# Gram kernels of a graph layer from the block triangle of W^T W

**Trace summary.** One profiled execution on the slowest core, in us unless ns is written; L12 is line 12 of the kernel. 1 busy time (PEld: TensorE's weight loads), 2 busy tenths in 40 slices (PEclk: granted clock), 3 DMA queues, 4 the chain that ended last, 5 costly groups with the idle time before them and its releaser, 6 DMA issues.

```text
span 1340.2 us, 21866 instructions
## 1 busy us (share of the span) xinstructions
PE 1246.2 (93%) x6864; PEld 1057.1 (79%) x6864; DVE 995.8 (74%) x2766; ACT 609.8 (46%) x1164; POOL 348.0 (26%) x363
## 2 busy tenths in 40 slices
PE   3779999999999999999999999999999999999995
PEld 2558878788887878888787888878788887878784
DVE  5566787877778787787878778787877878787534
ACT  4333544555354455535445453544545354454322
POOL 3222322321232232123223212322321232232101
PEclk9879999999999999999999999999999999999998
DMA  5000000000100000010000001000000100000000
GB/s 176 16 16 16 17 16 33 31 31 16 47 16 16 31 31 31 16 45 17 16 31 31 31 16 45 18 16 31 31 31 16 42 20 16 31 32 17 0 32 32
DMA packets 20522, 38.74 MB, mean 29 GB/s; under 512 B 1424, under 2 KB 2064, under 8 KB 20496
## 3 DMA queue, kind: packets, MB, share of 16 engines
q1 hardware_dynamic: 20496, 38.41, 7.9%
HBM read 21.63 MB, written 16.78 MB: 29 GB/s over the span
## 4 chain that ended last, share of the span: by engine, by line
PE 77%; DVE 13%; issue 6%; ACT 2%; DMA 1%; SPq 0%; DVEq 0%; POOL 0%; ACTq 0%; POOLq 0%
PE bank L618 24%; PE bank L620 23%; PE bank L619 23%; DVE g_g L1045 3%; PE bank L624 3%; PE bank L675 2%; DVE p_f L967 2%; PE bank L691 1%; DVE p_lo L901 1%; DVE ht_lo L901 1%; DMA x<-w_o_t_dram 1%; DVE k_f L1027 1%; PE bank L760 1%; DVE keep L1081 1%; DVE k_f L1069 1%
## 5 line engine op out<-in xcount | busy, mean ns | idle before, releaser
L274 POOL TENSOR_TENSOR rstd<-var,minus_half 128x2 f32<-128x2 f32 x64 | 47.7, 746 | 485.0 <-DVE var L928 485.0
L618 PE MATMUL bank<-z_hi 128*128 128x256 f32 x512 | 146.4, 286 | 0.0
L619 PE MATMUL bank<-z_lo,z_hi 128*128 128x256 f32 x512 | 145.1, 283 | 0.0
L620 PE MATMUL bank<-z_hi,z_lo 128*128 128x256 f32 x512 | 145.1, 283 | 0.0
L356 ACT ACTIVATE p_hi<-p_f 128x512 fp32r<-128x512 f32 x128 | 80.3, 631 | 130.7 <-DVE p_f L967 130.7
L901 DVE TENSOR_TENSOR z_lo<-bank,z_hi 128x512 fp32r<-128x512 f32 x128 | 85.3, 686 | 69.7 <-ACT z_hi L356 69.7
L298 POOL TENSOR_TENSOR p_sum<-p_sum,p_f 128x512 f32<-128x512 f32 x64 | 111.2, 1737 | 78.1 <-DVE p_f L967 76.4
L618 PE MATMUL bank<-p_hi,ha_hi 128*128 128x512 f32 x256 | 107.5, 420 | 20.3 <-DVE keep L1081 7.1
L356 ACT ACTIVATE z_hi<-bank 128x512 fp32r<-128x512 f32 x128 | 75.1, 587 | 107.9 <-PE bank L620 107.8
L618 PE MATMUL bank<-ht_hi,wl_hi 128*128 128x512 f32 x256 | 105.7, 413 | 15.0 <-DVE ht_lo L901 15.0
L901 DVE TENSOR_TENSOR p_lo<-p_f,p_hi 128x512 fp32r<-128x512 f32 x128 | 106.4, 853 | 4.3 <-ACT p_hi L356 4.3
(11 more groups left out here) (145 smaller groups left out, 3417.1 us busy)
## 6 DMA issues: line engine op xcount, KB each, us to landing
x_in<-x_dram SPq DMA_DIRECT2D x32, 512.0 KB, 3.2
out_dram<-keep SPq DMA_DIRECT2D x32, 512.0 KB, 2.8
keep<-w_v_dram SPq DMA_DIRECT2D x1, 1024.0 KB, 9.8
x<-w_o_t_dram SPq DMA_DIRECT2D x1, 1024.0 KB, 12.0
p_f<-w_lang_t_dram SPq DMA_DIRECT2D x1, 1024.0 KB, 14.1
keep<-w_grav_t_dram SPq DMA_DIRECT2D x1, 1024.0 KB, 5.0
h<-adj_ext_dram SPq DMA_DIRECT2D x1, 258.0 KB, 3.8
adjz<-adj_dram SPq DMA_DIRECT2D x1, 256.0 KB, 5.4
```

What stands on the lines that cost most here:

```text
L274: pool.tensor_tensor(rstd[:, j], var[:, j], minus_half[:], ALU.pow).then_inc(s_rstd[layer], 1)
L618: pe.matmul(o, a_hi, b_hi, start=first, stop=False)
L619: pe.matmul(o, a_hi, b_lo, start=False, stop=False)
L620: return pe.matmul(o, a_lo, b_hi, start=False, stop=last)
```

**Timings so far.**

| what | value |
|---|---|
| median of 3 runs | 1340.8 us (1339.47 to 1341.22) |
| span of the profiled execution | 1340.2 us, within the range of the timed runs |
| TensorE matmul busy | 1246.2 us, 93%, 6864 instructions |
| VectorE busy | 995.8 us, 74% |
| ScalarE busy | 609.8 us, 46% |
| GpSimd busy | 348.0 us, 26% |
| chain that ended last | TensorE 77%, VectorE 13%, issue 6% |
| granted TensorE clock, 100 to 1260 us | 1.00 |

**Task.**

```python
h = relu(layernorm(x)); x = x + L0(h)          # layer one: attention over columns, adj as its weight
h = relu(layernorm(x))                         # layer two, h is 256 x 512 for each of 32 samples
z_l = h @ W_lang.T;  z_g = h @ W_grav.T;  v = h @ W_V.T
zn  = z_l / max(norm(z_l), EPS)
A_l = max(zn @ zn.T, 0) * not_eye              # language kernel
sq  = sum(z_g * z_g)
d2  = max(sq + sq.T - 2 * z_g @ z_g.T, 0)
A_g = exp(-d2 / (2 * sigma * sigma)) * not_eye # gravity kernel
K   = w * rows_sum_to_one(A_l * adj) + (1 - w) * rows_sum_to_one(A_g * adj)
x   = x + (K @ v) @ W_O.T
```

**Change tried.** W^T W = M is symmetric. With T the block triangle of M with halved diagonal blocks, M = T + T^T, and h M h^T is a half h T h^T plus its transpose. The kernel loads the weights untransposed, makes T for both kinds at the start, makes Y from T in place of Z (10 instead of 16 blocks of products a kind), multiplies Y with h, and adds the transposed half.

```diff
-        ZL_BANK = [L1_BANK[j] for j in (0, 1, 0, 1)]
-        KT_BANK = [L1_BANK[j] for j in (2, 3)]
-        V_BANK = [L1_BANK[j] for j in (2, 3, 0, 3)]
-        GL_BANK = [L1_BANK[j] for j in (1, 2)]
-        ZG_BANK = [L1_BANK[j] for j in (3, 0, 1, 2)]
-        GG_BANK = [L1_BANK[j] for j in (0, 1)]
-        ROW_BANK = [L1_BANK[j] for j in (2, 3)]
+        Y_BANK = [L1_BANK[j] for j in (0, 1, 0, 1)]
+        KT_BANK = [L1_BANK[j] for j in (3, 3)]
+        V_BANK = [L1_BANK[j] for j in (2, 0, 1, 0)]
+        G_BANK = [L1_BANK[j] for j in (2, 3)]
+        ROW_BANK = L1_BANK[1]
+        E_SEQ = (3, 2, 1, 0)
...
             def z_block(e, hi, lo, psum, s_z):
                 m = slice(e * 128, (e + 1) * 128)
-                for d in range(NB):
-                    mm = three(psum[:], hi[:, d, m], lo[:, d, m], ht_hi[:, d], ht_lo[:, d], d == 0, d == NB - 1)
+                for d in range(e + 1):
+                    mm = three(psum[:], hi[:, d, m], lo[:, d, m], ht_hi[:, d], ht_lo[:, d], d == 0, d == e)
...
-                pe.wait_ge(*((s_vlo, 4 * i + 2), (s_vlo, 4 * i + 3), (s_glc, 2 * i + 1), (s_glc, 2 * i + 2))[e])
-                z_block(e, wg_hi, wg_lo, ZG_BANK[e], s_zg)
+                pe.wait_ge(*((s_vlo, 4 * i + 2), (s_vlo, 4 * i + 3), (s_zlo, 8 * i + 5), (s_zlo, 8 * i + 6))[j])
+                z_block(E_SEQ[j], tg_hi, tg_lo, Y_BANK[j], s_zg)
...
-                        mm = three(o, z_hi[:, e, m], z_lo[:, e, m], z_hi[:, e, n], z_lo[:, e, n],
+                        mm = three(o, z_hi[:, e, m], z_lo[:, e, m], ht_hi[:, e, n], ht_lo[:, e, n],
                                    e == 0, e == NB - 1)
...
-            def rows_of(i, b):
-                pe.wait_ge(s_rn, 2 * i + b + 1)
-                pe.wait_ge(s_sqg, 4 * i + 2 * b + 2)
-                pe.wait_ge(s_vlo, 4 * i + 4)
-                for t in range(CB):
-                    column_to_row(ROW_BANK[b][:, t * 128:(t + 1) * 128], r_norm[:, b, t:t + 1])
-                    mm = column_to_row(ROW_BANK[b][:, C + t * 128:C + (t + 1) * 128], sq_g[:, b, t:t + 1])
+            def other_half(b, g, s_t):
+                for t in range(CB):
+                    for u in range(CB):
+                        mm = pe.transpose(G_BANK[b][:, t * C + u * 128:t * C + (u + 1) * 128],
+                                          g[:, b, u, t * 128:(t + 1) * 128], ident[:])
+                mm.then_inc(s_t, 1)
+            def rows_of(i):
+                pe.wait_ge(s_rn, 2 * i + 2)
+                pe.wait_ge(s_zlo, 8 * i + 8)
+                for b in range(2):
+                    for t in range(CB):
+                        mm = column_to_row(ROW_BANK[:, b * C + t * 128:b * C + (t + 1) * 128], r_norm[:, b, t:t + 1])
                 mm.then_inc(s_bc, 1)
+            def m_block(d, w_hi, w_lo, s_m):
+                m, n = slice(d * 128, (d + 1) * 128), slice(d * 128, N)
+                for k in range(NB):
+                    mm = three(L1_BANK[d][:, 0:N - d * 128], w_hi[:, k, m], w_lo[:, k, m], w_hi[:, k, n], w_lo[:, k, n],
+                               k == 0, k == NB - 1)
+                mm.then_inc(s_m, 1)
...  TensorE's step
                 if late:
-                    rows_of(i - 1, 0)
+                    other_grav(i - 1, 0)
...
-                    rows_of(i - 1, 1)
-                h2_transpose(i, 1)
+                    other_grav(i - 1, 1)
+                h2_transpose(i, 1, late)
...
+                v_block(i, 0)
                 if late:
                     mix(i - 1, 0, 4 * i + 4, l0)
-                v_block(i, 0, late)
...
                 z_grav(i, 0)
+                other_lang(i, 0)
                 z_grav(i, 1)
+                other_lang(i, 1)
                 z_grav(i, 2)
                 if l0:
                     attend(i, p, 1, 0, late)
...
-                v_block(i, 3, late)
+                v_block(i, 3)
+                rows_of(i)
                 gram_grav(i, 0)
                 gram_grav(i, 1)
...  VectorE's step
                 if l0:
                     ha_take(p, 0, 0)
+                if late:
+                    distances(i - 1, 0)
+                if l0:
                     ha_take(p, 0, 1)
                 ht_low(i, 0)
+                if late:
+                    distances(i - 1, 1)
...
                 guard(i, 1)
+                z_low(i, 1, 0)
                 if l0:
                     ha_low(p, 1, 3)
                     p_low(p, 1, 3)
-                z_low(i, 1, 0, ZG_BANK[0])
-                z_low(i, 1, 1, ZG_BANK[1])
-                z_low(i, 1, 2, ZG_BANK[2])
+                both_lang(i, 0)
+                z_low(i, 1, 1)
+                both_lang(i, 1)
+                z_low(i, 1, 2)
```

More of the change, by code:

```diff
@@ L74, in adjacency_two_layer_kernel @@
         g_g = sb("g_g", [128, 2, CB, C])
-        rows = sb("rows", [128, 2, 2, C])
+        rows = sb("rows", [128, 2, C])
         k_f = sb("k_f", [128, 2, CB, C])
@@ L127, in adjacency_two_layer_kernel @@
         s_wlo = sem("s_wlo")
+        s_ml, s_mg = sem("s_ml"), sem("s_mg")
+        s_tlhi, s_tllo = sem("s_tlhi"), sem("s_tllo")
+        s_tghi, s_tglo = sem("s_tghi"), sem("s_tglo")
         s_ovhi, s_ovlo = sem("s_ovhi"), sem("s_ovlo")
@@ L178, in adjacency_two_layer_kernel @@
         s_dist = sem("s_dist")
-        s_csq = sem("s_csq")
+        s_lt, s_gt = sem("s_lt"), sem("s_gt")
+        s_rl = sem("s_rl")
         s_exp = sem("s_exp")
@@ L280, in weight_low @@
                 src = p_f[:] if k == 2 else keep[:].rearrange("p b t n -> p (b t) n")
-                hi, lo = ((wl_hi, wl_lo), (wg_hi, wg_lo))[k - 2]
-                pool.tensor_tensor(lo[:], src, hi[:].bitcast(fp32), ALU.subtract).then_inc(s_wlo, 1)
+                hi, lo = ((ht_hi, ht_lo), (tg_hi, tg_lo))[k - 2]
+                for d in range(NB):
+                    last = pool.tensor_tensor(lo[:, d], src[:, d], hi[:, d].bitcast(fp32), ALU.subtract)
+                last.then_inc(s_wlo, 1)
             def h_low(p, b):
@@ L300, in mask_scaled @@
             def mask_scaled(i, b):
-                pool.wait_ge(s_rows, 2 * i + b + 1)
+                pool.wait_ge(s_rows, i + 1)
                 for t in range(CB):
-                    last = pool.tensor_tensor(k_f[:, b, t], adjz[:, t], rows[:, b, 0], ALU.mult)
+                    last = pool.tensor_tensor(k_f[:, b, t], adjz[:, t], rows[:, b], ALU.mult)
                 last.then_inc(s_mrn, 1)
@@ L414, in ht_high @@
                 act.wait_ge(s_ht, 4 * i + f + 1)
+                if isinstance(i, int) and i == 0:
+                    act.wait_ge(s_ml, 4)
                 act.wait_ge(s_v, 4 * i)
@@ L432, in v_high, with half_lang, half_grav @@
                 copy(v_hi[:, f], V_BANK[f][:]).then_inc(s_vhi, 1)
-            def gram_copy(i, b, g, psum, s_g, s_copied):
-                act.wait_ge(s_g, 2 * i + b + 1)
+            def half_lang(i, b):
+                act.wait_ge(s_gl, 2 * i + b + 1)
                 act.wait_ge(s_k, 4 * i)
-                copy(g[:, b].rearrange("p t n -> p (t n)"), psum[:]).then_inc(s_copied, 1)
+                copy(g_l[:, b].rearrange("p t n -> p (t n)"), G_BANK[b][:]).then_inc(s_glc, 1)
+            def half_grav(i, b):
+                act.wait_ge(s_gg, 2 * i + b + 1)
+                act.wait_ge(s_sqg, 4 * i + 2 * b + 2)
+                act.wait_ge(s_k, 4 * i)
+                for t in range(CB):
+                    last = act.activation(g_g[:, b, t], G_BANK[b][:, t * C:(t + 1) * C], ACT.Identity,
+                                          bias=less_g[:, b, t:t + 1])
+                last.then_inc(s_ggc, 1)
             def kt_high(i, b):
@@ L442, in kt_high, with row_copy @@
                 copy(kt_hi[:, b].rearrange("p t n -> p (t n)"), KT_BANK[b][:]).then_inc(s_kthi, 1)
-            def row_copy(i, b):
-                act.wait_ge(s_bc, 2 * i + b + 1)
+            def row_copy(i):
+                act.wait_ge(s_bc, i + 1)
                 act.wait_ge(s_mrn, 2 * i)
-                act.wait_ge(s_dist, 2 * i)
-                copy(rows[:, b].rearrange("p t n -> p (t n)"), ROW_BANK[b][:]).then_inc(s_rows, 1)
+                copy(rows[:].rearrange("p b n -> p (b n)"), ROW_BANK[:]).then_inc(s_rows, 1)
             def exponentials(i, b):
                 act.wait_ge(s_dist, 2 * i + b + 1)
-                act.wait_ge(s_csq, 2 * i + b + 1)
-                act.wait_ge(s_gate, 7)
-                for t in range(CB):
-                    act.activation(g_g[:, b, t], g_g[:, b, t], ACT.Exp, scale=sig[:, 4:5],
-                                   bias=c_sq[:, b, t:t + 1]).then_inc(s_exp, 1)
+                act.wait_ge(s_gate, 6)
+                act.activation(g_g[:, b], g_g[:, b], ACT.Exp, scale=sig[:, 3:4]).then_inc(s_exp, 1)
             def k_scaled(i, b):
@@ L478, in wov_high, with tri_high, tl_high, tg_high @@
                 copy(wov_hi[:, d], L1_BANK[d][:]).then_inc(s_ovhi, 1)
+            def tri_high(t_hi, d, s_done):
+                if d + 1 < NB:
```

(201 more changed lines are left out.)

105 lines of the change are left out of this document (50 added, 55 removed).

**Predicted.** TensorE, busy in 93% of the span, was taken to set the end. Net 5.0 us lost over 15 steps gave 1340.8 + 75 - 6 + 4 = 1414 us; predicted 1410 us, range 1365 to 1435.

**After the run.** New time over old: 1.115, so slower.

The changed kernel takes 1496.2 us (median of 4 runs, 1492.0 to 1496.8) against 1341.0 us before: 1.115 times as long, 95% interval 1.114 to 1.117. That is 155 us more, and above the forecast range.

The account below looks back on a forecast made before the run.

Parts of the forecast that it names:

- the pace of the work behind the waits: TensorE after each wait: waits priced by length, matmuls at 0.235 us each, with no term for a slower clock.
- Work removed: TensorE's Z matmuls: 36 of 96 leave each pair, twelve transposes come in; about 107 us less in 16 pairs.
- First wait: Gravity blocks sharing two banks: block 2 waits until VectorE has drained block 0; attention starts 3.1 us later.
- Second wait: rows_of ahead of the gravity Grams waits 4.6 us for GpSimd's second inverse norm; this half loses 2.9 us.
- The language half: Before attention: nine fewer matmuls, at most 2.1 us, but VectorE is loaded there; 1 us gained.
- Start and last step: 48 product matmuls ahead of the loop cost about 4 us; the last step, without layer one, gains about 6 us.
- The way to the other side: VectorE's chains fit TensorE's shorter sequence, both waits vanish, about 1240 us; chance of faster 0.08.

**Why the prediction was right in direction and wrong in size.**

The main cause of the 155 us: two new waits of TensorE in each step, one for the drain of a shared PSUM bank (60.9 us in all) and one for the inverse norms (69.2 us in all), and a TensorE clock at half for some microseconds with every long wait (about 83 us in all). With both waits taken away by moving three calls, the same arithmetic took 1323.0 us instead of 1496.2 us. A third wait of each step, ahead of the first attention, is 36.5 us longer in all than before. Over the span, TensorE's idle time grew by 161.4 us, which these three waits make up, and its busy time fell by only 6.5 us although each pair has 36 products fewer.

- **The step that failed: the pace of the work behind the waits.** The forecast priced each wait by its length and all work at the pace of the kernel before, where the granted clock was 1.00 from 100 to 1260 us; a loss of clock was no term of its sum, and no reason was given. It came to +5.0 us a step. Measured: +10.6 us in the step read, +10.4 us on the mean of 15. Behind the wait for the bank the clock read 0.50 and 0.64 in two windows of 4 us, behind the wait for the inverse norms 0.57, and the 48 unchanged matmuls of the Grams took 7.09 us instead of 5.75. With 678 matmuls of no use put into the three long waits, so that TensorE never stood idle for long, the clock rose from 0.921 to 0.985. The busy time rose by 83 us less than these matmuls are worth, 5.5 us a step, which is about what the forecast lacked. The kernel was 57 us faster, while the releases came as late as ever. The page "TensorE: Matmul & The Clock Gate" of the Trainium skill, section "HAM oscillation — how this bites in real kernels", describes a matmul kernel in which each wait for a transfer makes the engine throttle again, so that the next stretch starts at the low clock; this trace agrees for a wait on another engine, with 0.50 behind the 4.16 us wait.
- **Work removed.** The forecast said 36 of 96 product matmuls a pair leave for 12 more transposes, 107 us in 16 pairs. The changed kernel's busy time does not show it, since it only fell from 1246.2 to 1239.7 us. With both waits gone the busy time was 1174.8 us, 71 us below the kernel before, at a clock still short of full (0.968). So the saving is real, and clock loss had eaten nearly all of it.
- **First wait, the third gravity block for its bank: right.** Forecast: TensorE is there 4.4 us before the subtraction that VectorE makes only behind its second guard is done. Measured: 4.16 us, released by exactly that subtraction. With this drain moved ahead in the queues of ScalarE and VectorE, and nothing else, the kernel took 1421.4 us.
- **Second wait, the row transposes for the second inverse norm: right.** Forecast: a chain of 7.9 us from the reciprocal row, less what TensorE has to do meanwhile, so 4.6 us. Measured: 4.62 us, in 15 steps. The change itself had moved these transposes ahead of the gravity Grams; in the kernel before they stood behind them. With them behind the two Grams again the kernel took 1391.4 us.
- **The language half, forecast 1 us shorter: near by luck.** It came out 0.3 us longer, of which about 1.5 us are the slow clock, so that without it the forecast would have been met. But two of its terms were wrong and cancelled. The forecast counted nine fewer matmuls (2.1 us) ahead of the first attention, and there are 18, 30 language products in place of 48 (4.2 us). It allowed 1.1 us for VectorE's load, and a third wait of 3.13 us stands ahead of the first attention, where it had been 0.5 us. Fewer matmuls only bring TensorE there earlier: VectorE adds the mix to the output 17.1 us after the language blocks begin in the kernel before and 16.8 us after in the changed one. With the V block put back between mix and attention the kernel took 1492.7 us, 3.5 us less, so that moved call is not the reason. That VectorE's queue sets this wait was read from its timeline; no run took load off VectorE.
- **Start and last step.** Forecast: 4 us more ahead of the loop and 6 us less in the last step. Measured: 3.7 us more (98.26 against 94.53 us to the first language block) and 4.6 us less (74.8 against 79.4 us from the last one to the end). The 48 product matmuls counted ahead of the loop are 96 in the kernel, with 320 columns on the mean; the cost was near all the same.
- **The way to the other side** in the forecast was that the waits vanish and about 1240 us remain. With the two waits removed it was 1323 us. There the wait ahead of the first attention is still 36.8 us longer than in the kernel before (43.9 against 7.1 us), the waits for other low parts and sums of VectorE (p_lo, ht_lo, k_f) are 18.5 us longer together, and the clock is 0.968 against 0.986. No run took these away.

The changed arithmetic is thus a small gain (0.988 of the time before, 0.986 to 0.989) once three calls stand elsewhere, and a loss of 11.5% with these calls where the change put them.

**What to carry to other kernels.**

When work is taken from the engine that sets the end, every release it waits for must be laid against its shorter sequence: a bank that two blocks now share, or a small chain through other engines that used to end just under the cover of TensorE's work (here from the transposed reciprocal row over ScalarE, VectorE and GpSimd to the inverse norm, 7.9 us). A wait of 4 us on TensorE then cost more than 4 us here: the work behind it ran at half the pace until the clock was back. Taking away the waits of 61 and 69 us in all took 34 and 43 us of busy time with them. The kernel before ran its loop at a clock of 1.00 and gave no sign of that price.

**What the runs showed of the hardware.**

- Idle time, not the amount of work, decided the clock here: with 678 matmuls more in the waits the kernel ran at 0.985 instead of 0.921 and ended 57 us earlier.
- The slow stretch need not begin at the wait. After the wait of 3.13 us that ends at 732.11 the clock still read 1.00 in the window from 732 to 733, and 0.50 from 734 to 737, while TensorE worked.
- A VectorE operation with both inputs in SBUF was slower beside GpSimd: in the changed kernel the masking of one 128x256 block, started at 725.74, took 1.53 us while GpSimd summed p_f from 725.53 on, and 0.41 us at 717.82 with GpSimd idle. The page "SBUF — State Buffer" of the Trainium skill, section "SBUF: two separate sides", says that such an operation and a GpSimd one take turns on a shared pair of ports, each for a whole instruction; these lines agree with it:

```profile
717.82 0.41 DVE L1140 SCALAR_TENSOR_TENSOR g_g<-g_g,adjz 128x256 f32<-128x256 f32 x1
...
725.74 1.53 DVE L1140 SCALAR_TENSOR_TENSOR g_g<-g_g,adjz 128x256 f32<-128x256 f32 x1
```

```profile
725.53 1.45 POOL L299 TENSOR_TENSOR p_sum<-p_f 128x512 f32<-128x512 f32 x1 [12.77 <-DVE p_f L1048]
```
